# Graph attention on one core: comparisons per tile, probabilities left in PSUM, columns and windows laid out by the host

## The diff under test

The one-hots of a quad in the slot, sums and collect stages are made by four `tensor_scalar`, one for each tile, with the tile's column as the scalar operand, where one `tensor_tensor` with two broadcast operands made all four. The probabilities stay in two PSUM tiles, from which VectorE's product reads them, and ScalarE's copy goes. The host hands over `src` and `dst` by lane, so the transposes of TensorE and their casts and copies go; it also hands over x as shifted halves, so the windows are four plain loads, issued by ScalarE at the start of `stage_tables` and not by SyncE in `stage_places`. The histogram compares each digit with constants, 8 parts of 208 tiles with 29 comparisons each, in place of 52 pairs of broadcast comparisons. Three casts move to ScalarE.

```diff
-HIST_TILES = 32
-HIST_TURNS = TILES // HIST_TILES // 2
+HIST_PARTS = 8
+HIST_TILES = TILES // HIST_PARTS
@@ stage_tables @@
-            sp.dma_start(src_rows[:], src.rearrange("(g p) e -> p g e", p=P)).then_inc(loaded, 16)
+            sp.dma_start(src_i[:], src_by_lane).then_inc(lanes_in, 16)
...
+            sp.dma_start(dst_cols[:], dst_by_lane).then_inc(lanes_in, 16)
...
+        @block.scalar
+        def _(act):
+            n = HALVES // 4
+            for j in range(0, HALVES, n):
+                act.dma_start(x_win[:, j:j + n, :], x_windows[:, j:j + n, :]).then_inc(sh.x_landed, 16)
...
-            dve.wait_ge(loaded, 64)
-            dve.tensor_copy(src_f[:], src_rows[:]).then_inc(cast, 1)
+            dve.wait_ge(loaded, 48)
...
-            dve.tensor_copy(rel_f[:], rel_i[:]).then_inc(cast, 1)
...
-            for n, (a, g0) in enumerate(quads):
-                m = min(4, groups - g0)
-                to = (sh.src_cols, sh.rel_cols)[a]
-                dve.wait_ge(turned, n + 1)
-                dve.tensor_copy(to[:, g0 * P:(g0 + m) * P].rearrange("p (g t) -> p g t", t=P),
-                                ps[n % 4][:, 0:m, :]).then_inc(copied, 1)
+            dve.tensor_copy(sh.bins[:], iota_i[:])
+            dve.tensor_copy(sh.lane[:], lane_i[:])
+            dve.wait_ge(lanes_in, 32)
+            dve.tensor_scalar(rel_cols_i[:], dst_cols[:], P - 1, None, ALU.bitwise_and).then_inc(lane_bits, 1)
+            dve.tensor_copy(sh.bins_b[:], iota_i[:])
+            dve.wait_ge(lane_bits, 1)
+            dve.tensor_copy(sh.rel_cols[:], rel_cols_i[:])
+            dve.tensor_copy(sh.src_cols[:], src_i[:])
...
-            pe.wait_ge(cast, 2)
             pe.wait_ge(made, 4)
-            for n, (a, g0) in enumerate(quads):
-                m = min(4, groups - g0)
-                if n >= 4:
-                    pe.wait_ge(copied, n - 3)
-                for j in range(m):
-                    ins = pe.transpose(ps[n % 4][:, j, :], (src_f, rel_f)[a][:, g0 + j, :], sh.ident[:])
-                ins.then_inc(turned, 1)
-            pe.wait_ge(copied, len(quads))
...
@@ bins_hot @@
 def bins_hot(dve, sh, cols, to, it, d, k):
 
-    return dve.tensor_tensor(to, sh.bins_b[:, None, :].to_broadcast([P, QUAD, HALVES]),
-                             cols.bin_b[:, quad_tiles(it, d, k), None].to_broadcast([P, QUAD, HALVES]),
-                             ALU.is_equal)
+    for u in range(QUAD):
+        ins = dve.tensor_scalar(to[:, u], sh.bins_b[:], cols.bin[:, quad_tile(it, d, k, u)], None, ALU.is_equal)
+    return ins
...
@@ stage_places @@
         def _(sp):
-            load_windows_of(sp, x_win, x.rearrange("(b p) c -> p b c", p=P), loaded)
-            sp.wait_ge(loaded, N_WINDOWS_LOADED)
+            sp.wait_ge(sh.x_landed, 16 * 4)
...
-            def turns(it, last):
-                for k in range(2):
-                    wait(pe, hot_set[k], it.after())
-                    for o in range(HIST_TILES // OCTET):
-                        first = isinstance(it.q, int) and it.q == 0 and k == 0 and o == 0
-                        eight = slice(o * OCTET, (o + 1) * OCTET)
-                        ins = pe.matmul(pairs_ps[0:OCTET * HIGHS],
-                                        high_hot[:, k, eight, :].rearrange("p t b -> p (t b)"),
-                                        low_hot[:, k, eight, :].rearrange("p t b -> p (t b)"), start=first,
-                                        stop=last and k == 1 and o == HIST_TILES // OCTET - 1)
-                    ins.then_inc(added[k], 1)
-            run_turns(pe, turns, HIST_TURNS)
+            for n in range(HIST_PARTS):
+                k = n % 2
+                pe.wait_ge(hot_set[k], n // 2 + 1)
+                for o in range(HIST_TILES // OCTET):
+                    ins = pe.matmul(pairs_ps[0:OCTET * HIGHS], high_hot[:, k, o].rearrange("p b t -> p (b t)"),
+                                    low_hot[:, k, o].rearrange("p b t -> p (b t)"),
+                                    start=(n == 0 and o == 0),
+                                    stop=(n == HIST_PARTS - 1 and o == HIST_TILES // OCTET - 1))
...
-            dve.tensor_copy(src_i[:], sh.src_cols[:]).then_inc(split, 1)
+            dve.tensor_scalar(high_i[:], src_i[:], 10, None, ALU.arith_shift_right).then_inc(split, 1)
+            dve.tensor_scalar(low_i[:], src_i[:], 6, LOWS - 1, ALU.arith_shift_right, ALU.bitwise_and).then_inc(split, 1)
             dve.wait_ge(split, 1)
-            dve.tensor_scalar(high_i[:], src_i[:], 10, None, ALU.arith_shift_right).then_inc(split, 1)
+            dve.tensor_copy(high_b[:], high_i[:]).then_inc(split, 1)
             dve.wait_ge(split, 2)
-            dve.tensor_copy(cols.bin_b[:], high_i[:]).then_inc(split, 1)
-            dve.wait_ge(split, 3)
-            dve.tensor_scalar(high_i[:], src_i[:], 6, LOWS - 1, ALU.arith_shift_right, ALU.bitwise_and).then_inc(split, 1)
+            dve.tensor_copy(low_b[:], low_i[:]).then_inc(split, 1)
             dve.wait_ge(split, 4)
-            dve.tensor_copy(digit_b[:], high_i[:]).then_inc(split, 1)
-            dve.wait_ge(split, 5)
-
-            def turns(it, last):
-                for k in range(2):
-                    t = it.q * (2 * HIST_TILES) + k * HIST_TILES
-                    at = slice(t, t + HIST_TILES) if isinstance(it.q, int) else bass.ds(t, HIST_TILES)
-                    wait(dve, added[k], it.before())
-                    dve.tensor_tensor(high_hot[:, k], sh.bins_b[:, None, 0:HIGHS].to_broadcast([P, HIST_TILES, HIGHS]),
-                                      cols.bin_b[:, at, None].to_broadcast([P, HIST_TILES, HIGHS]), ALU.is_equal)
-                    dve.tensor_tensor(low_hot[:, k], sh.bins_b[:, None, 0:LOWS].to_broadcast([P, HIST_TILES, LOWS]),
-                                      digit_b[:, at, None].to_broadcast([P, HIST_TILES, LOWS]), ALU.is_equal)\
-                        .then_inc(hot_set[k], 1)
-            run_turns(dve, turns, HIST_TURNS)
-
+            for n in range(HIST_PARTS):
+                k, at = n % 2, slice(n * HIST_TILES, (n + 1) * HIST_TILES)
+                if n >= 2:
+                    dve.wait_ge(added[k], n // 2)
+                for v in range(HIGHS):
+                    dve.tensor_scalar(high_hot[:, k, :, v], high_b[:, at].rearrange("p (o t) -> p o t", t=OCTET), float(v),
+                                      None, ALU.is_equal)
+                for v in range(LOWS):
+                    ins = dve.tensor_scalar(low_hot[:, k, :, v], low_b[:, at].rearrange("p (o t) -> p o t", t=OCTET), float(v), None, ALU.is_equal)
+                ins.then_inc(hot_set[k], 1)
+            dve.tensor_scalar(high_i[:], src_i[:], 6, None, ALU.arith_shift_right).then_inc(split, 1)
+            dve.tensor_scalar(low_i[:], src_i[:], P - 1, None, ALU.bitwise_and).then_inc(split, 1)
...
-            dve.tensor_scalar(high_i[:], src_i[:], 6, None, ALU.arith_shift_right).then_inc(split, 1)
-            dve.wait_ge(split, 6)
-            dve.tensor_scalar(src_i[:], src_i[:], P - 1, None, ALU.bitwise_and).then_inc(split, 1)
-            dve.wait_ge(split, 7)
-            dve.tensor_copy(cols.bin_b[:], high_i[:]).then_inc(split, 1)
-            dve.tensor_copy(cols.bin[:], high_i[:]).then_inc(split, 1)
-            dve.tensor_copy(cols.tail[:, :, 0], src_i[:]).then_inc(split, 1)
...
-            act.wait_ge(ready, 4)
+            act.wait_ge(numbered, 2)
+            act.activation(cols.tail[:, :, 1], edge_i[:], ACT.Copy)
+            act.wait_ge(split, 6)
+            act.activation(cols.bin[:], high_i[:], ACT.Copy)
+            act.activation(cols.tail[:, :, 0], low_i[:], ACT.Copy)
...
@@ stage_slots, VectorE @@
             dve.memset(rows[:, :, :, D:ROW], 0.0).then_inc(cleared, 1)
             dve.memset(ones[:], 1.0).then_inc(ready, 1)
             dve.wait_ge(cleared, 1)
-            dve.wait_ge(curv.loaded, 32)
...
             start_ahead(dve, spread, 2)
+            dve.wait_ge(curv.loaded, 32)
...
@@ stage_sums @@
                 if k % 2 == 0:
                     wait(dve, slots_in[k // 2], it.after(d, 16))
                 wait(dve, slot_summed[k], it.before(d))
-                u = k % 2 * QUAD
-                dve.tensor_tensor(slot_hot[:, k], sh.iota[:, None, :].to_broadcast([P, QUAD, P]),
-                                  slots[:, k // 2, u:u + QUAD, D + 1:D + 2].to_broadcast([P, QUAD, P]),
-                                  ALU.is_equal).then_inc(slot_hot_set[k], 1)
+                for u in range(QUAD):
+                    ins = dve.tensor_scalar(slot_hot[:, k, u], sh.iota[:], slots[:, k // 2, k % 2 * QUAD + u, D + 1:D + 2],
+                                            None, ALU.is_equal)
+                ins.then_inc(slot_hot_set[k], 1)
...
@@ stage_attention: tiles @@
-        probs = sc.sb("probs", [P, 2, CHUNKS, HEADS])
...
-        back_ps = sc.ps("back_ps", (P, P))
+        back_ps = [sc.ps(f"back_ps{i}", (P, CHUNKS, HEADS)) for i in range(2)]
...
@@ TensorE @@
 
```

(79 more changed lines are left out.)

31 lines of the change are left out of this document (10 added, 21 removed).

## The program it belongs to

```python
def L0(x, src, dst):                      # _mean_aggregate: segment sum / count
    return x @ W_self + b_self + 0.5 * (mean_aggregate(x[src], dst, n) @ W_s2d + b_s2d) \
                               + 0.5 * (mean_aggregate(x[dst], src, n) @ W_d2s + b_d2s)

def L1(x, src, tgt, curv):
    x_norm = layernorm(x, g1, be1)
    q, k, v = ((x_norm @ W + b).reshape(n, 8, 16) for W, b in ((Wq, bq), (Wk, bk), (Wv, bv)))
    scores = einsum('ehd,ehd->eh', q[src], k[tgt]) / 4 + (curv @ Wc + bc)
    p = exp(scores - segment_max(scores, tgt)[tgt])
    probs = p / segment_sum(p, tgt)[tgt]
    x = x + zeros_like(x).at[src].add((probs[:, :, None] * v[tgt]).reshape(-1, 128)) @ Wo + bo
    return x + relu(layernorm(x, g2, be2) @ W1 + b1) @ W2 + b2

x = layernorm(x + L0(x, src, dst))
x = layernorm(x + L1(x, src, dst, edge_attr_128))
```

## Where the time went without the edit

| measure | value |
| --- | --- |
| time, median of 3 runs | 8884.81 us (8878.91 to 8885.27) |
| profiled execution: its time, its span | 8897.04 us, 8893.6 us |
| busy: PE, weight load, VectorE, ScalarE, GpSimd | 5698.4, 4741.2, 5220.4, 1935.8, 6595.4 us |
| 0 to 40 us: VectorE busy, GB/s | 24.25 us, 147 |
| 40 to 80 us: VectorE busy, GB/s | 39.86 us, 251 |
| 80 to 120 us: VectorE busy, GB/s | 35.91 us, 62 |
| 120 to 160 us: GpSimd busy (its first 19 instructions of the slot stage) | 17.86 us |
| 300 to 2500 us (slots): VectorE, GpSimd busy | 1684.04, 1680.41 us |
| 2560 to 4600 us (sums): VectorE, GpSimd busy | 906.51, 1516.57 us |
| 4760 to 6700 us (attention): VectorE, GpSimd busy | 1358.85, 1481.39 us |
| 6900 to 8850 us (collect): VectorE, GpSimd busy | 802.16, 1480.69 us |

### One profiled run, no edit

How to read it: one execution, slowest core, us unless ns; L and a number is a source line. 1 busy time by engine, 2 the same in 40 slices (tenths; PEclk the granted TensorE clock), 3 DMA queues, 4 the chain that set the end, 5 groups by cost and what they waited for, 6 DMA issues and landing times. The chain is left out here.

```text
span 8893.6 us, 133168 instructions
## 1 busy us (share of the span) xinstructions
PE 5698.4 (64%) x28447; PEld 4741.2 (53%) x28448; DVE 5220.4 (59%) x15352; ACT 1935.8 (22%) x6350; POOL 6595.4 (74%) x6669
## 2 busy tenths in 40 slices
PE   5877788888556666766765555555553555555555
PEld 4666666666455555555544344434443455555555
DVE  8777777777634444444447767777674344444443
ACT  0111111111145555555521111111110011111111
POOL 3777777777677777777757777777776777777776
PEclk6777777777678888888877877778775565656665
DMA  6444444444344444444446666666663222222221
GB/s 143 125 125 127 127 126 126 125 127 126 101 109 128 126 126 128 128 128 125 127 114 157 158 156 156 155 158 157 157 156 82 56 58 58 58 58 58 58 58 51
DMA packets 1162030, 1028.13 MB, mean 116 GB/s; under 512 B 292755, under 2 KB 1002087, under 8 KB 1161975
## 3 DMA queue, kind: packets, MB, share of 16 engines
q1 hardware_dynamic: 948983, 587.50, 25.9%
q0 software_dynamic: 212992, 440.04, 18.5%
HBM read 751.47 MB, written 275.46 MB: 115 GB/s over the span
## 5 line engine op out<-in xcount | busy, mean ns | idle before, releaser
L862 POOL DMA_INDIRECT slot_tab<-p_rows,p_slot_idx x1664 | 1737.8, 1044 | 523.5 <-issue 434.7
L1792 POOL DMA_INDIRECT b_qs<-q_tab,b_gat_idx x1664 | 1637.7, 984 | 512.1 <-issue 448.0
L1161 POOL DMA_INDIRECT a_xs<-x,a_gat_idx x1664 | 1614.6, 970 | 534.7 <-issue 487.6
L2110 POOL DMA_INDIRECT d_rows<-messages,d_idx x1664 | 1600.3, 962 | 532.0 <-issue 476.0
L2131 PE MATMUL d_sum_ps<-d_rows,d_hot 128*128 128x128 f32 x3328 | 765.2, 404 | 855.8 <-issue 579.9
L1810 PE MATMUL b_kv_ps<-b_win,b_hot_t 128*128 128x256 f32 x3328 | 1101.6, 500 | 145.0 <-DVE b_hot_t L1923 135.7
L2131 PEld LDWEIGHTS d_sum_ps<-d_rows,d_hot 128*128 128x128 f32 x3328 | 678.0, 302 | 934.7 <-issue 636.2
L1810 PEld LDWEIGHTS b_kv_ps<-b_win,b_hot_t 128*128 128x128 f32 x3328 | 843.9, 262 | 354.8 <-DVE b_hot_t L1923 159.3
L1181 PE MATMUL a_sum_ps<-a_xs,a_hot 128*128 128x132 f32 x3328 | 610.3, 340 | 494.6 <-issue 455.9
L1181 PEld LDWEIGHTS a_sum_ps<-a_xs,a_hot 128*128 128x128 f32 x3328 | 540.2, 243 | 589.0 <-issue 523.8
L1338 DVE TENSOR_TENSOR a_slot_hot<-bins,a_slots 128x512 f32<-128x512 f32 x416 | 289.1, 695 | 777.6 <-DMA a_slots<-slot_tab 427.4
(11 more groups left out here) (248 smaller groups left out, 9837.2 us busy)
## 6 DMA issues: line engine op xcount, KB each, us to landing
a_slots<-slot_tab SPq DMA_DIRECT2D x208, 528.0 KB
p_attr_t<-edge_attr SPq DMA_DIRECT2D x416, 256.0 KB, 2.8
messages<-b_message SPq DMA_DIRECT2D x416, 256.0 KB, 2.5
p_rel<-rel_rows SPq DMA_DIRECT2D x416, 128.0 KB, 3.5
b_rel<-rel_rows SPq DMA_DIRECT2D x416, 128.0 KB, 4.0
b_win<-kv_win SPq DMA_DIRECT2D x416, 128.0 KB, 3.9
slot_tab<-p_rows,p_slot_idx POOLq DMA_INDIRECT x1664
a_xs<-x,a_gat_idx POOLq DMA_INDIRECT x1664
```

What stands on the lines that cost most here:

```text
L862: pool.indirect_dma_start(sh.slot_tab, bass.IndirectOffsetOnAxis(ap=slot_idx[:, k, u:u + 1], axis=0), rows[:, k, u, :], None).then_inc(sca ...
L1161: pool.indirect_dma_start(xs[:, k, u, 0:D], None, x, bass.IndirectOffsetOnAxis(ap=gat_idx[:, k, u:u + 1], axis=0)).then_inc(gathered[k], 16)
L1792: pool.indirect_dma_start(qs[:, k % 4, u, :], None, sh.q_tab, bass.IndirectOffsetOnAxis(ap=gat_idx[:, k % 4, u:u + 1], axis=0)).then_inc(g ...
L2110: pool.indirect_dma_start(rows[:, k, u, :], None, sh.messages, bass.IndirectOffsetOnAxis(ap=idx[:, k, u:u + 1], axis=0)).then_inc(gathered ...
```

## Measured

New time over old: 0.9763, so faster.

| | before | after |
| --- | --- | --- |
| time, median of 4 runs each | 8885.04 us (8878.91 to 8891.4) | 8675.15 us (8669.4 to 8677.85) |
| ratio | | 0.9763, 95% interval 0.9746 to 0.978 |
| span of the profiled execution | 8893.6 us | 8676.0 us |
| busy: PE, VectorE, ScalarE, GpSimd | 5698.4, 5220.4, 1935.8, 6595.4 us | 5663.6, 5294.1, 1923.0, 6384.8 us |

The kernel became 210 us faster, five times what was forecast. VectorE works 74 us more; the busy time that fell is GpSimd's, by 210.6 us. The profiled execution of the kernel before took 8897.0 us, 12 us more than the median, and that of the changed kernel 8677.9 us, so between the two profiles the difference is 218 us and not 210.

What follows compares the result with a forecast made beforehand. GpSimd issuing indirect transfers, four stages of 1664 each, was taken as the bound. Savings of 20 (slot-stage waits) + 15 (histogram) + 15 (transposes) - 10 (windows) = 40 us gave 8845 us, range 8755 to 8905.

Steps and rivals of the forecast that it cites:

- What bounds the kernel: Whole kernel: GpSimd issuing indirect transfers, four stages of 1664 each; slot stage 2261 us, sums 2149 us, collect 2132 us.
- What could be given back: Slot, sums and collect stages: little more than GpSimd's waits of 88, 47 and 56 us; 20 us counted, in slot stage.
- The rival: Four stages: 4992 small tensor_scalar hold up GpSimd's issue, 25 ns per transfer, 125 us, giving 8970 us; held unlikely, slower 0.16.
- VectorE's own work: One-hots per quad: slot stage 969 ns becomes 0.6 to 0.9 us; sums and collect 695 ns becomes four times about 200 ns.
- The start: First 140 us, before the first scatter, mostly serial on VectorE: 15 us saved, about 15 us saved, 10 us lost.
- all three terms: Before the first scatter: histogram 15 us saved, transposes with casts and copies about 15 us saved, windows 10 us lost.
- The prediction's 10 us: Before the first scatter: 12.8 MB of windows run beside the tables' small loads and stores, 10 us lost.

## Review

### Why the prediction was wrong

**What bounds the kernel: right.** The prediction held that GpSimd's issuing of 6656 indirect transfers paces four stages. GpSimd's busy time fell by 210.6 us and the span by 217.6, from profile to profile.

**What could be given back: wrong, and this is the step that failed.** The prediction took the busy time of a transfer (1044 ns in the slot stage, 970 and 962 ns in two others) as a fixed price and looked for gains only in GpSimd's waits for other engines, 88 us in the slot stage, of which it counted 20; the one-hots of the sums and collect stages and the probabilities in PSUM it put at nothing. Measured were 98 us less in the slot stage, 38 in the sums stage, 51 in the attention stage and 23 in the collect stage. The waits gave nothing: GpSimd's idle time in the slot stage is 523.5 us before and 521.4 after. The busy time was no fixed price. A transfer usually takes 0.94 to 0.96 us; the means above that came from transfers that began while VectorE ran an instruction that blocked them, and these took up to 1.72 us; after the change none takes over 1.23 us. This time over the usual, the excess, was 304.1 us in the whole kernel before and is 97.4 us after (290.6 and 93.3 us when added up to the nanosecond).

**The main cause.** An indirect transfer of GpSimd, which reads its indices from SBUF, cannot get going while VectorE runs an instruction with two tensor operands in SBUF; it ends later by nearly what was left of that instruction. The change removed four large ones: the one-hots of three stages (969, 695 and 688 ns, 416 times each) and the product of the messages (685 ns, 416 times). Three runs show it. The kernel before with nothing changed but the place of one operand of two one-hots, PSUM for SBUF, took 8719.6 us for 8874.8, while those one-hots stayed at 970 and 692 ns. The changed kernel with the probabilities back in SBUF took 8723.0 us, its attention stage's transfers 1628.0 us for 1587.1, with its idle time at 511.7 us as before. The changed kernel with its one-hots as four short tensor_tensor with both operands in SBUF took 8719.3 us: of the 108.4 us of excess that the long one-hot of the slot stage caused, 33.3 were there with four short tensor_tensor and 3.1 with four tensor_scalar. So splitting the instruction did about 75 of 105 us in that stage and the one-operand form, which is also shorter, the rest; with one operand in PSUM and nothing split 105 us went as well. In the attention stage, where nothing was split, the operand did all.

How the wait depends on what is left of the instruction, in the kernel before, for the product of the messages:

| left of the product when the transfer begins, us | transfers | mean excess, us |
| --- | --- | --- |
| 0.0 to 0.1 | 40 | 0.01 |
| 0.2 to 0.3 | 23 | 0.13 |
| 0.4 to 0.5 | 19 | 0.35 |
| 0.6 to 0.7 | 63 | 0.52 |
| over 0.7 (both begin together) | 7 | 0.01 |

The excess is what is left, less about 0.1 us. After the change it is 0.00 in every row. The Trainium skill, in "SBUF — State Buffer", section "SBUF: two separate sides", says that VectorE and GpSimd share one pair of ports under an exclusive lock, which VectorE takes in its two-port modes or with two SBUF inputs, the latter only against a GpSimd operation that reads SBUF. The traces agree: with 0.4 to 0.5 us of the product left, 0.35 us of excess with both operands in SBUF and none with one of them in PSUM. They do not agree with what the Trainium skill says there next, that the one that starts first has the ports for its whole instruction and the other fully blocks: in the kernel before, 306 one-hots of the sums stage began during a transfer and took 693 ns on average, the 110 others 701 ns, so VectorE was not held up.

**The rival: right about the place, wrong in its sign.** The prediction named as the strongest way to a slower end that the 4992 new tensor_scalar hold up GpSimd's issue, 25 ns on each, and held it unlikely since transfers issued during such an operation mostly kept 0.95 us. That holds for transfers already under way when the operation begins, but it is the beginning of a transfer that counts. In the same trace 107 transfers began during the slot stage's tensor_scalar of 512 elements, and some 60 of them were over 0.04 us longer than usual. The new, short ones do hold transfers up a little, 3.1, 5.6 and 6.3 us in the three stages; what they replaced had cost 108.4, 41.2 and 26.3 us. The question to ask was what the old instructions already cost GpSimd.

**VectorE's own work: the sizes were nearly right, and without effect.** Four tensor_scalar of 196 were put at 0.6 to 0.9 us; on the timeline four take 0.80 us. For the sums stage 0.1 us more for each quad was forecast; four take 0.87 us for 0.69 before. VectorE is 74 us busier in all, and the kernel is faster.

**The start: the sign was right, all three terms were off, and their errors in part cancelled, which was luck.** The prediction had 15 us from the histogram, 15 us from the transposes, and 10 us lost to the windows, which now load beside the small loads: 20 us in all. The first scatter goes out 6.4 us sooner. The counting stage, with its comparisons down from 65.6 to 29.7 us, is 33.2 us shorter, from its first VectorE instruction to that of the next stage. The part of the tables after its first load is only 2.6 us shorter: two casts and two rounds of copies on VectorE, 6.1 us together, went, and three instructions that take 3.0 us came. And VectorE begins its first large instruction at 45.0 us and not at 12.6; 30 us of this are the windows. With them loaded one stage later it begins at 15.1 us, the first scatter goes out at 101.5 us and not at 131.4, and the kernel takes 8650.1 us. The prediction's 10 us came from no row; 12.85 MB at the 387 GB/s of the first 40 us are 33 us. The Trainium skill, in "DMA: Bandwidth & Descriptors", section "Issuing engines are not separate DMA queues", says that transfers from different issuing engines run on the same 16 DMA engines and interleave; the trace agrees: SyncE's load of dst by rows landed 37.0 us after its issue with ScalarE's windows beside it, and 7.1 us after it with the windows one stage later.

**What stays open.** The collect stage's 22.7 us follow the same pattern in the sorted transfers, but no run changed that stage by its operand alone. A stage's sum also moves when only other stages are touched: with two operands of the slot and sums stages in PSUM, the attention stage fell by 13.6 us. Of these 5 us are 3 ns on every transfer, which stays unexplained, and the rest is less excess, 59.9 us for 68.6; the likely reason, how the beginnings of transfers fall against VectorE's instructions, was not tested.

### What to carry to other kernels

Where GpSimd's indirect transfers pace a stage, compare their mean with the shortest of them on the timeline: the difference is what VectorE costs them, and it is found by looking at what VectorE runs when each long one begins. Then see which long VectorE instructions have two tensor operands in SBUF, and put one operand in PSUM, make it a scalar operand, or cut the instruction into short ones, even where VectorE gets busier by it. Before a large load is moved ahead, ask which small loads will share its time; at the very start of a kernel everything waits for them.

### What the runs showed of the hardware

- Only the beginning of an indirect transfer is exposed. One that began at 1503.31 us, 0.40 us before a 0.97 us one-hot with two SBUF operands, took 0.97 us; one that began 0.25 us into such a one-hot took 1.55 us. VectorE does not pay: in the sums stage its one-hot took 693 ns when it began during a transfer, 701 ns otherwise.
- A tensor_scalar, with one tensor operand, can block as well: with 0.3 to 0.4 us left of the slot stage's tensor_scalar of 512 (515 ns), 22 transfers took 0.21 us more on average. These and the scalar_tensor_tensor that picks the slot, which reads two tensors in SBUF (420 ns), are most of what is left in that stage after the change: 18.7 and 28.0 us.
- A tensor_tensor of 784 with one operand in PSUM is not slower than with both in SBUF, 970 against 969 ns.
